# Segment tables in small pieces during the first pass, and query rounding moved behind the last square root of the third layer's finish

## The diff under test

In the first pass the comparison that makes `nextB` runs in seven pieces of 4 blocks behind groups 13 to 19, and the penalties run in fourteen pieces of 2 blocks behind groups 23 to 36, with a scan for each block. In the projection the scaled queries are written to `H` itself instead of a buffer of their own; ScalarE rounds them into a small ring `hi`, and GpSimd copies that to its place in `Q3`, which shares the memory of `H`, behind its first subtraction. In the third layer's finish ScalarE rounds nothing before turn 5 (i >= NG); then it rounds ten tiles in turn 5, ten in turn 6, and the last five behind the loop.

```diff
--- before.py
+++ after.py
@@ -567,6 +567,23 @@
                                 window = acc[:, ds(blocks[u], 1), 0:F + 2].rearrange("p a c -> p (a c)")
                                 nc.vector.tensor_tensor(window, window, PS[t % WIN][:, 0:F + 2], ALU.add).then_inc(added, 1)
 
+                        def same_node(b):
+                            dve.wait_ge(d_in, 16 * 2 * H3)
+                            some = slice(b, b + 4)
+                            nc.vector.tensor_tensor(nextB[0:R, some, 1:P], dB[0:R, some, 1:P], dB[0:R, some, 0:P - 1], ALU.is_equal)
+                            nc.vector.tensor_tensor(nextB[R:2 * R, some, 1:P][:, :, ::-1], dB[R:2 * R, some, 1:P], dB[R:2 * R, some, 0:P - 1], ALU.is_equal)
+
+                        def penalties(b):
+                            some = slice(b, b + 2)
+                            nc.vector.memset(dB[:, some, 1:P], 0.0)
+                            step(nc.vector.tensor_scalar(pen_next[:, some, :], nextB[:, some, :], BIG, -BIG, ALU.mult, ALU.add))
+                            step(nc.vector.tensor_copy(dB[:, some, 0:1], nextB[:, some, 0:1]))
+                            step(nc.vector.memset(nextB[:, some, 0:1], 0.0))
+                            for n in (b, b + 1):
+                                last = nc.vector.tensor_tensor_scan(pen_row[:, n, :], nextB[:, n, :], dB[:, n, :], 0.0, ALU.mult, ALU.max)
+                            step(last)
+                            nc.vector.tensor_scalar(pen_row[:, some, :], pen_row[:, some, :], BIG, -BIG, ALU.mult, ALU.add)
+
                         def segments(part):
                             if part == 0:
                                 dve.wait_ge(ends_in, 32)
@@ -577,24 +594,12 @@
                                 step(nc.vector.memset(c0[:, 1, :].rearrange("o (b i) -> o b i", i=NB)[:, :, NB - 1:NB], 0.0))
                                 nc.vector.tensor_copy(cont0[:, :], c0[0:1, 0, ::NB]).then_inc(c_ready, 1)
                             elif part == 1:
-                                dve.wait_ge(d_in, 16 * 2 * H3)
-                                nc.vector.tensor_tensor(nextB[0:R, :, 1:P], dB[0:R, :, 1:P], dB[0:R, :, 0:P - 1], ALU.is_equal)
-                                step(nc.vector.tensor_tensor(nextB[R:2 * R, :, 1:P][:, :, ::-1], dB[R:2 * R, :, 1:P], dB[R:2 * R, :, 0:P - 1], ALU.is_equal))
-                            elif part == 2:
                                 dve.wait_ge(c_in, 16 * 2 * H3)
                                 step(nc.vector.tensor_copy(nextB[:, :, 0:1], ccol.unsqueeze(2)))
                                 step(nc.vector.tensor_reduce(all_c, nextB, AX, ALU.min))
                                 step(nc.vector.tensor_scalar(all_c, all_c, BIG, -BIG, ALU.mult, ALU.add))
                                 dve.sem_inc(f_ready, 1)
-                            elif part == 3:
-                                nc.vector.memset(dB, 0.0)
-                                step(nc.vector.tensor_scalar(pen_next[:, :, :], nextB, BIG, -BIG, ALU.mult, ALU.add))
-                                step(nc.vector.tensor_copy(dB[:, :, 0:1], nextB[:, :, 0:1]))
-                                step(nc.vector.memset(nextB[:, :, 0:1], 0.0))
-                            elif part == 4:
-                                step(nc.vector.tensor_tensor_scan(flat(pen_row[:, :, :]), flat(nextB), flat(dB), 0.0, ALU.mult, ALU.max))
-                                step(nc.vector.tensor_scalar(pen_row[:, :, :], pen_row[:, :, :], BIG, -BIG, ALU.mult, ALU.add))
-                            elif part == 5:
+                            elif part == 2:
                                 dve.wait_ge(f_in, 32)
                                 step(nc.vector.memset(pen_tile[:, :, :, :, :], -BIG))
                                 for n in range(2):
@@ -613,7 +618,11 @@
                             add_windows(g)
                             if g + 2 < NH:
                                 one_hots(g + 2)
-                            at = {10: 0, 13: 1, 22: 2, 23: 3, 26: 4, 40: 5}.get(g)
+                            if 13 <= g < 20:
+                                same_node(4 * (g - 13))
+                            if 23 <= g < 37:
+                                penalties(2 * (g - 23))
+                            at = {10: 0, 22: 1, 40: 2}.get(g)
                             if at is not None:
                                 segments(at)
 
@@ -1463,10 +1472,10 @@
             def __init__(self, scope, layer, rows, onto):
                 ln = str(layer)
                 self.layer, self.rows, self.onto = ln, rows, onto
-                names = "ld_w xt_ready xt_taken mm_ready mm_taken hi_ready mid_ready low_ready rest1_ready rest2_ready".split()
+                names = "ld_w xt_ready xt_taken mm_ready mm_taken hi_ready hi_taken mid_ready low_ready rest1_ready rest2_ready".split()
                 (self.ld_w, self.xt_ready, self.xt_taken, self.mm_ready, self.mm_taken,
-                 self.hi_ready, self.mid_ready, self.low_ready, self.rest1_ready, self.rest2_ready) = [sem(f"p3{ln}_{n}") for n in names]
-                self.q = held(scope, f"q{ln}", [P, 2 * GRP, F])
+                 self.hi_ready, self.hi_taken, self.mid_ready, self.low_ready, self.rest1_ready, self.rest2_ready) = [sem(f"p3{ln}_{n}") for n in names]
+                self.hi = held(scope, f"q_hi{ln}", [P, 4, F], BF16)
                 self.rest = held(scope, f"rest{ln}", [P, 4, F])
                 self.out_done = [sem(f"p3{ln}_out{u}") for u in range(2)]
                 self.wq = held(scope, f"wq{ln}", [P, 2, 1024])
@@ -1527,7 +1536,9 @@
             def round_queries(self, act, t):
                 if t < NT:
                     act.wait_ge(self.mm_taken, 2 * t + 1)
-                    nc.scalar.copy(Q3[:, t, 0, :], self.q[:, t % (2 * GRP), :]).then_inc(self.hi_ready, 1)
+                    if t >= 4:
+                        act.wait_ge(self.hi_taken, t - 3)
+                    nc.scalar.copy(self.hi[:, t % 4, :], H[:, t, :]).then_inc(self.hi_ready, 1)
                 if 0 <= t - 1 < NT:
                     act.wait_ge(self.rest1_ready, t)
                     nc.scalar.copy(Q3[:, t - 1, 1, :], self.rest[:, (t - 1) % 4, :]).then_inc(self.mid_ready, 1)
@@ -1540,7 +1551,9 @@
                     pool.wait_ge(self.hi_ready, t + 1)
                     if t >= 4:
                         pool.wait_ge(self.low_ready, t - 3)
-                    nc.gpsimd.tensor_tensor(self.rest[:, t % 4, :], self.q[:, t % (2 * GRP), :], Q3[:, t, 0, :], ALU.subtract).then_inc(self.rest1_ready, 1)
+                    nc.gpsimd.tensor_tensor(self.rest[:, t % 4, :], H[:, t, :], self.hi[:, t % 4, :], ALU.subtract).then_inc(self.rest1_ready, 1)
+                    pool.wait_ge(self.rest1_ready, t + 1)
+                    nc.gpsimd.tensor_copy(Q3[:, t, 0, :], self.hi[:, t % 4, :]).then_inc(self.hi_taken, 1)
                 if 0 <= t - 1 < NT:
                     pool.wait_ge(self.mid_ready, t)
                     nc.gpsimd.tensor_tensor(self.rest[:, (t - 1) % 4, :], self.rest[:, (t - 1) % 4, :], Q3[:, t - 1, 1, :], ALU.subtract).then_inc(self.rest2_ready, 1)
@@ -1560,9 +1573,7 @@
                     dve.wait_ge(self.out_done[i % 2], i // 2 * 32)
                 qk, vs = PS[2 * (t % 3)], PS[2 * (t % 3) + 1]
                 dve.wait_ge(self.mm_ready, 2 * t + 1)
-                if t >= 2 * GRP:
-                    dve.wait_ge(self.rest1_ready, t - 2 * GRP + 1)
-                nc.vector.scalar_tensor_tensor(self.q[:, t % (2 * GRP), :], qk[:, 0:F], 0.125, b_all[:, 0:F], ALU.mult, ALU.add)
+                nc.vector.scalar_tensor_tensor(H[:, t, :], qk[:, 0:F], 0.125, b_all[:, 0:F], ALU.mult, ALU.add)
                 nc.vector.tensor_tensor(self.kv[:, i % 2, n, 0:F], qk[:, F:512], b_all[:, F:2 * F], ALU.add).then_inc(self.mm_taken, 1)
                 dve.wait_ge(self.mm_ready, 2 * t + 2)
                 by_head = lambda ap: ap.rearrange("p (h c) -> p h c", h=H3)
@@ -1694,10 +1705,10 @@
                             if i + 2 < NG:
                                 squares(i + 2)
                             copies(i - 2, 3, GRP)
-                            for t in range((i - 3) * GRP, (i - 2) * GRP):
-                                if t >= 0:
+                            if i >= NG:
+                                for t in range((i - NG) * 2 * GRP, (i - NG + 1) * 2 * GRP):
                                     pr.round_queries(act, t)
-                        for t in range((NG - 1) * GRP, NT + 2):
+                        for t in range(4 * GRP, NT + 2):
                             pr.round_queries(act, t)
 
                     @block.tensor
```

## What the kernel has to compute

```python
x = layernorm(x + gat(x))            # layer 0: two heads, sums over the edges of a node
x = layernorm(x + gru(x))            # layer 1: typed edges
x = layernorm(x + hyperbolic(x))     # layer 2: softmax over a node's edges; ends with norm, tanh, clip
x = layernorm(x + transformer(x))    # layer 3: two attention convolutions

def transformer_conv(x, ...):        # 4 heads of 64
    q, k, v = x @ Wq + bq, x @ Wk + bk, x @ Wv + bv
    e = edge_attr @ We + be
    alpha = einsum(q[dst], k[src] + e) / 8
    ex = exp(alpha - segment_max(alpha, dst)[dst])
    msg = (v[src] + e) * (ex / segment_sum(ex, dst)[dst])
    return segment_sum(msg, dst) + x @ Ws + bs
```

## The kernel as it stood

| | |
|---|---|
| median of 3 runs | 3934.12 us |
| profiled execution | 3931.01 us, span 3929.2 us |
| busy: TensorE / VectorE / ScalarE / GpSimd | 74% / 69% / 49% / 64% |
| first pass, GpSimd's gathers (x440) | from 61.6 to 625.0 us; issue 942 / 949 / 8594 ns (least, median, most) |
| part of it that GpSimd sat idle | 165.8 us, of it 97.9 us issue |
| VectorE, one-hot write, 128x1024 bf16 (x55) | 503 ns |
| third layer's finish | about 2050 to 2191 us |
| ScalarE, one rounding (x50 of the first of three) | 407 ns (median) |
| GpSimd, one subtraction, 128x256 f32 | 0.67 us, 0.63 us from start to start |

### Profiler output for the unedited kernel

The page is one execution under the profiler, slowest core; times in us unless marked ns, Lnnn a source line. Parts: engine busy times, 40 slices in busy tenths (PEclk is TensorE's granted clock), DMA queues, the critical chain, the costliest instruction groups (busy, mean ns, idle before and its releaser), DMA issues. The chain is left out here.

```text
span 3929.2 us, 55865 instructions
## 1 busy us (share of the span) xinstructions
PE 2890.3 (74%) x12421; PEld 1987.9 (51%) x12421; DVE 2726.2 (69%) x6440; ACT 1938.3 (49%) x5841; POOL 2504.7 (64%) x2336
## 2 busy tenths in 40 slices
PE   5666764677777956777757688888887788888883
PEld 4444552444444634445433466666663466666662
DVE  3556567555553554666666599999996599999997
ACT  3454444111111332333334477777774377777775
POOL 3777773677775017777731788777761687777770
PEclk7777776899997976887888899999998899999996
DMA  4765554777777214444432799999983699999992
GB/s 149 158 163 143 160 158 100 217 233 226 234 228 202 68 53 130 131 133 133 133 77 94 190 222 220 210 218 211 214 188 119 181 225 216 216 211 214 215 207 83
DMA packets 364137, 676.12 MB, mean 172 GB/s; under 512 B 65281, under 2 KB 167665, under 8 KB 363826
## 3 DMA queue, kind: packets, MB, share of 16 engines
q0 software_dynamic: 162048, 406.78, 46.4%
q1 hardware_dynamic: 197666, 261.96, 20.4%
q10 hardware_dynamic: 4112, 3.83, 0.3%
HBM read 582.61 MB, written 89.74 MB: 171 GB/s over the span
## 5 line engine op out<-in xcount | busy, mean ns | idle before, releaser
L1779 POOL DMA_INDIRECT t_kv<-kv_tab,srcT x440 | 695.4, 1580 | 226.9 <-issue 115.2
L1981 PE MATMUL bank<-t_kv,t_oh 128*128 128x260 f32 x1760 | 529.0, 414 | 144.9 <-DVE acc L1849 97.1
L1340 POOL DMA_INDIRECT grow<-h_tab,srcT x440 | 417.7, 949 | 197.9 <-issue 96.6
L493 POOL DMA_INDIRECT grow<-h_tab,srcT x440 | 430.6, 979 | 165.8 <-issue 97.9
L1775 POOL DMA_INDIRECT t_kv<-kv_tab,srcT x440 | 440.4, 1001 | 134.1 <-issue 129.2
L808 POOL DMA_INDIRECT grow<-x_tab,srcT x440 | 416.8, 947 | 153.6 <-issue 97.5
L1951 PE MATMUL bank<-we,t_aT 128*128 128x256 f32 x1760 | 450.5, 402 | 22.6 <-DMA t_aT<-attrT_tab 20.8
L1934 ACT ACTIVATE t_kv<-t_kv 128x64 f32<-128x64 f32 x1760 | 461.7, 333 | 0.0
L1981 PEld LDWEIGHTS bank<-t_kv,t_oh 128*128 128x128 f32 x1760 | 290.6, 196 | 259.4 <-issue 122.1
L943 PE MATMUL bank<-grow,oh 128*128 128x272 f32 x880 | 301.0, 450 | 135.9 <-DMA grow<-x_tab,srcT 87.3
L1951 PEld LDWEIGHTS bank<-we,t_aT 128*128 128x128 f32 x1760 | 354.7, 205 | 79.9 <-DMA t_aT<-attrT_tab 22.5
(11 more groups left out here) (385 smaller groups left out, 5130.9 us busy)
## 6 DMA issues: line engine op xcount, KB each, us to landing
t_aT<-attrT_tab SPq DMA_DIRECT2D x110, 512.0 KB, 5.6
H<-in_edge_attr SPq DMA_DIRECT2D x440, 64.0 KB
attrT_tab<-H SPq DMA_DIRECT2D x55, 512.0 KB
t_ohT<-place_tab SPq DMA_DIRECT2D x110, 256.0 KB
H<-lo_tab SPq DMA_DIRECT2D x55, 256.0 KB
grow<-h_tab,srcT POOLq DMA_INDIRECT x880, 2.8
place_tab<-H SPq DMA_DIRECT2D x55, 256.0 KB, 2.6
wbig<-place_tab SPq DMA_DIRECT2D x55, 256.0 KB
```

Source lines behind the costliest of these rows:

```text
L493: nc.gpsimd.indirect_dma_start(out=grow[:, t % RA, :], out_offset=None, in_=h_tab, in_offset=bass.IndirectOffsetOnAxis(ap=srcT[:, t:t + 1] ...
L1340: nc.gpsimd.indirect_dma_start(out=grow[:, t % R2, :], out_offset=None, in_=h2_tab, in_offset=bass.IndirectOffsetOnAxis(ap=srcT[:, t:t + 1 ...
L1779: nc.gpsimd.indirect_dma_start(out=kv[:, u, :], out_offset=None, in_=kv_tab, in_offset=row, compute_op=ALU.add).then_inc(g_ready[u], 16)
L1981: nc.tensor.matmul(PS[4 + t % WIN3][:, 0:LHW], oh[:, t % OHS, :], kv[:, t % UB, F:KVW], start=True, stop=True).then_inc(products, 1)
```

## Timing with the edit

Change in run time: +0.37%.

The changed kernel takes 3942.35 us (median of 10 runs, 3938.8 to 3945.7). The kernel before, run beside it, took 3927.4 us (median of 10, 3921.97 to 3935.28), less than the 3934.12 us of its first three runs. The ratio is 1.0037, 95% interval 1.0027 to 1.0047: 15 us slower.

What follows compares the result with a forecast made beforehand. The prediction took GpSimd's gather issue to pace the first pass and the rounding backlog to end the third layer's finish. From 3934.1 us, minus 10.5, plus 16, plus 2, it forecast 3942 us, range 3930 to 3953.

Steps and rivals of the forecast that it cites:

- The gain in the first pass: First pass: long bf16 VectorE operations stretch GpSimd's gather issues; pieces under 0.5 us delay none, 10.5 us gained.
- The room for the pieces on VectorE: First pass: the pieces add some 1.7 us a group, which fits VectorE's wait of 1.4 to 3.2 us for gathers.
- TensorE's gap: Third layer's finish: the 2.87 us gap follows from a tanh 5 us behind rounding; it closes, about 4.9 us.
- The end of the finish: Third layer's finish: 25 tiles left instead of 15, at 1.7 us each; ends near 2207 against 2190.6, 16 us lost.
- The way out that the prediction named: GpSimd's copy costs only 0.1 us a tile, the finish ends only 6 us late, and the time is 3930.
- TensorE's stall: Third layer's finish: ten tiles stand before ScalarE's next transposed copy, so TensorE stalls some 9 us.
- The projection between the attention layers: It loses about 2 us at its end by the longer GpSimd chain.
- The sum: Whole kernel: 3934.1 - 10.5 + 16 + 2, about 3942 us.

## Afterwards

### Why the kernel became slower, and where the prediction was right

**The main cause.** The third layer's finish became 21.9 us longer (187.9 to 209.8 us from the last gather of the third pass to the first of the attention), more than the tables gained. The chain of roundings on ScalarE and subtractions on GpSimd ends the phase. From ScalarE's copy of the fourth-last turned tile to the end of the last rounding it took 25.4 us before and 53.3 us after. Before, 15 tiles were left to round behind that copy; in the changed kernel it is all 25, since ScalarE rounds nothing before it. And each tile costs GpSimd 1.72 us instead of 1.26 us, since GpSimd now also copies the first rounded number (0.40 us, and its start waits for the subtraction). With the new rounding order and GpSimd's copy, but the tables left as they were, the kernel took 3956.41 us beside 3932.3 us.

**Two halves of the loss.** With ScalarE's old order put back into the changed kernel the finish was 11.9 us shorter, and the kernel took 3930.07 us beside 3932.3 us. With GpSimd's copy moved to ScalarE and the late order kept, it was 10.2 us shorter, at 3935.37 us beside 3932.3 us. Each by itself takes out about half of the 21.9 us. Against the kernel before, the changed one lost 15 us; by the medians the order is therefore worth more, 17 us, and the copy 12 us.

**A start that no run tested.** ScalarE's last square root in the finish stood at 2113.68 us, and its first rounding at 2142.31 us, behind the norm and nine copies of turned tiles in program order, six of which waited 3.28 us for TensorE. GpSimd had nothing to do all this time. The loss is that of a start behind these copies. No run kept the square roots ahead of the rounding and began to round right behind the last one; what that would take stays open.

**The gain in the first pass, predicted as 10.5 us: the size was right in the stage, the rule behind it too wide.** The step was that GpSimd sets the pace with a gather every 1.25 us, that a long bf16 operation of VectorE holds a gather up for its own length, and that pieces of under 0.5 us don't. From its first gather to its last the pass took 552.9 us instead of 563.4 us, 10.5 us less, and the longest gather fell from 8.59 to 1.19 us. With the one long scan cut into 28 that ran back to back for 8.95 us, the gathers beside them lasted 0.95 us and the kernel took 3923.48 us beside 3930.43 us; so for the scan it is the length of one operation that counts, and spreading it over groups wasn't needed. But length and bf16 alone don't do it: beside a bf16 reduction of 3.89 us in the kernel before, the gathers took 0.94 to 0.95 us. Those that held one up were the scan, the comparisons, and a memset with a multiply behind it. With the tables alone changed, the kernel was 7.5 us faster by the medians (3924.82 beside 3932.3 us), 3 us less than forecast; the interval reaches to 10 us, and whether anything is lost on the way isn't settled.

The Trainium skill, SBUF — State Buffer, section "SBUF: two separate sides", says that an operation of VectorE in a two-port mode, or one with two SBUF inputs beside a GpSimd operation that reads SBUF, holds a pair of ports shared with GpSimd for its whole length, and that GpSimd can't write the descriptors of its own DMAs while a two-port operation runs. By that rule the trace agrees: one gather issue of 8.59 us over a scan with two SBUF inputs and a multiply that together last 8.7 us, and none held up beside the reduction with one input. That 28 short scans, with two inputs as well, left every issue at 0.96 us or less is shown by the run and not told there. No run here shows the ports themselves.

**The room for the pieces on VectorE, put at 1.7 us a group: right.** The forecast was that VectorE has this much time to spare in a group. The pieces take 1.9 us from the first memset to the last multiply, and the gathers kept their pace.

**TensorE's gap, predicted to close for about 4.9 us: right, and worth 6.1 us.** The gap of 2.87 us came from a tanh behind the rounding. In the changed kernel the turned tiles up to the fourth-last are copied without that gap, and from the first square of the finish to the copy of the fourth-last tile it takes 107.7 us instead of 113.8 us: 6.1 us less. The backlog of rounding starts behind that copy, so it starts 6.1 us sooner; the stretch behind it grew by 27.9 us (25.4 to 53.3), and the two together are the 21.8 us of the loss.

**The end of the finish, predicted as 16 us later: the direction was right, the term was too small.** The measured one is 21.9 us. The 1.7 us a tile were right (1.72), and so was the stall (9 us predicted, 10.27 measured). The way out that the prediction named, that GpSimd's copy costs only 0.1 us a tile, fell: it costs 0.46 us. The step that was mis-sized is the stretch from the copy of the fourth-last tile to the end of the last rounding: 46.6 us in the sum, 53.3 us in the trace. Of the 6.7 us, 3.0 lie ahead of the copy of the last turned tile (21.6 us forecast, 24.6 measured). The ten tiles in it took 17.1 us, as forecast, but after its stall TensorE ran a tile in 6.78 us instead of 3.60, at a granted clock of 0.50. The other 3.7 us lie behind that copy (25 us forecast, 28.7 measured). Fifteen tiles at 1.72 us are 25.8 us; a clearing of the sums, 1.23 us, now stands in GpSimd's queue between two of them, and the last tile's way through both engines comes on top.

**TensorE's stall, told as part of the loss: it costs 3.1 us.** With five tiles instead of ten ahead of the next copy the stall fell from 10.27 to 0.53 us, and the stretch from the copy of the fourth-last tile to the end of the last rounding from 53.3 to 50.3 us. That is what GpSimd's pause in it lost, 2.59 us instead of 5.67. The tiles that aren't rounded before the copy have to be rounded later, at the same 1.72 us, so most of the stall is covered. The kernel took 3939.52 us beside 3930.43 us, 9.1 us slower where the changed one was 15 us slower, with intervals that overlap; a part beyond the stage stays open.

**The projection between the attention layers, predicted 2 us longer:** from its first sums to the next gather it lasted 117.7 us before and 118.0 us after. GpSimd's last subtraction did end 2.0 us later, as forecast, but the next gather came only 8.62 us behind it instead of 10.29 us. In the four runs with GpSimd's copy this distance is 8.47 to 8.87 us, in the four without it 10.08 to 10.45 us. So the chain had some 1.7 us to spare there, which the prediction put at nothing; what else ended the phase before isn't shown.

**The sum.** The time of 3942.35 us is the one that was named, but in part by chance: it was reckoned from 3934.12 us, and the kernel before took 3927.4 us in the runs beside the changed one. The forecast difference was 8 us, the measured one 15 us. The finish was 6 us under-priced and the projection 2 us over-priced. With the 7.5 us that the tables gave by the medians, 21.9 us of the finish and 0.3 us of the projection make 14.7 us.

### What to carry to other kernels

When two engines hand work to each other, count the slower one's time per tile and the number of tiles left behind the last event that holds them back; that product is the least that the end of the phase takes (25 times 1.72 us are 43 us of the 53.3 us here), and the slower one's pauses and other work come on top. An off-path helper that is idle for most of a stage can be the one that ends it once its work is pushed to the end, and an operation added to it then costs its full length for every tile. A long VectorE operation next to gathers issued by GpSimd should be looked for in the longest gather and not in the mean: some hold a gather up and others don't. The scan that did could simply be cut where it stood.

### What the runs showed of the hardware

- One indirect gather issue on GpSimd, 0.95 us by itself, took 8.59 us beside a bf16 scan of 7.61 us and a multiply of 1.09 us. Beside 28 scans of one block, back to back for 8.95 us, gathers took 0.94 to 0.96 us.
- Beside a bf16 reduction of 3.89 us (128x3584, one input) gathers took 0.94 to 0.95 us. Beside two comparisons of 2.02 and 2.04 us they took 2.00 and 1.74 us.
- Cutting the scan costs VectorE 1.3 us (8.95 against 7.61 us for the same 3584 entries).
- GpSimd's bf16 copy of 128x256 took 0.40 us, its f32 subtraction of that shape 0.67 us; a tile with two subtractions took 1.26 us, and 1.72 us with the copy and a wait.
- After 10.27 us without work TensorE's granted clock was 0.50, and a tile that had taken 3.60 us took 6.78 us. With the late rounding alone, the tables as before, it took 5.78 us behind the same 10.27 us.
